# Lead-in of layer 1's cross attention restructured, expert weights loaded ahead, and nine layer norms cut in halves, in a two-layer Perceiver kernel

### What does this kernel compute?

```python
x = x + L0_xattn(ln(x), ctx)      # one head, 1601 keys
x = x + L0_attn(ln(x))            # 16 heads, causal, 64 tokens
x = x + L0_ffn(ln(x))             # 8 experts, top 2, silu(x w1) * (x w3) @ w2
x = x + L1_xattn(ln(x), ctx, mask)   # 16 heads, cross attention, self attention, gelu FFN, three norms
x = x + L1_attn(ln(x))            # 16 heads, fake quantisation
x = x + L1_ffn(ln(x))             # 8 experts, top 2, relu
# in L1_xattn:
k = ctx @ ck_w + ck_b; v = ctx @ cv_w + cv_b; q = x @ cq_w + cq_b
probs = softmax(q k^T / sqrt(8) + mask)
```

### What was edited?

Slot -2 is gone. Keys and values of batch 0 are made between the self attention of layer 0 and its expert block, with their own context buffer, and stacked while the experts run. The constant rows of the stacks come from a small DRAM tensor by DMA in place of full-size ScalarE copies, and matmuls contract over 100 rows in place of 128. The queries are projected, split and stacked in two halves of tokens, of which the first begins inside the last expert's steps. The two whole memsets of the value areas become memsets of half their columns, one before the experts and one after. Expert weights 0 and 1 of both blocks are loaded and split ahead of the layer norm before their block. All nine layer norms are done in two halves of four tiles.

```diff
+        def ln_statistics(r, part, src):
+            a, b = ln_parts(r)[part]
+            for t in range(a, b):
+                V.bn_stats(stats_all[:, t, :], src[:, t, :]).then_inc(ln_stats, 1)
...
+        def ln_all_vector(r, src, dst):
+            for part in range(len(ln_parts(r))):
+                ln_statistics(r, part, src)
+            for part in range(len(ln_parts(r))):
+                ln_normalise(r, part, src, dst)
...
         def ln_all_gpsimd(r):
-            G.wait_ge(ln_var, r + 1)
-            G.tensor_tensor(rstd_all[:, :], var_all[:, :], minus_half.broadcast_to([128, PAIRS]), ALU.pow).then_inc(ln_rstd, 1)
+            for part, (a, b) in enumerate(ln_parts(r)):
+                G.wait_ge(ln_var, ln_count(r, part))
+                G.tensor_tensor(rstd_all[:, a:b], var_all[:, a:b], minus_half.broadcast_to([128, b - a]), ALU.pow).then_inc(ln_rstd, 1)
...
         def transpose_tensor(r, src, normalised=None):
             for h in range(2):
+                if normalised is not None:
+                    T.wait_ge(ln_xn, PAIRS * normalised + 4 * h + 4)
...
         def slots(eng, slot):
-            for n in (-2, -1, 0, 1):
+            for n in (-1, 0, 1):
...
# SyncE
-            heads_done(sp, "a0")
-            moe_sync(sp, "e0", (...))
+            at(sp, "ca_p", "pc", 5)
+            moe_sync(sp, "e0", experts0, (0, 1))
...
+            stack_queries(0, [(g, k) for g in range(4) for k in range(3) if (g + k) % 2 == 0])
+            sp.wait_ge(P["e0_v"].sem, P["e0_v"].n)
+            rows(KS[1], 0, 2, KPAD)
+            stack_queries(1, [(g, k) for g in range(4) for k in range(3)])
...
-            heads_done(sp, "a2")
-            moe_sync(sp, "e1", (...))
+            at(sp, "l1_p", "cy")
+            moe_sync(sp, "e1", (...), range(EXPERTS))
# GpSimd
             attn_gpsimd("a0")
+            moe_gpsimd("e0", True, (0, 1))
...
+            heads_done(nc.gpsimd, "a0")
+            G.memset(VA[0][:, :, :, 16:32], 1.0).then_inc(consts_ready, 1)
             ln_all_gpsimd(2)
-            moe_gpsimd("e0", True)
-            g.wait_ge(P["e0_v"].sem, P["e0_v"].n)
-            G.memset(VA[0], 1.0).then_inc(consts_ready, 1)
-            G.memset(VA[1], 1.0).then_inc(consts_ready, 1)
...
             attn_gpsimd("a1")
+            moe_gpsimd("e1", False, (0, 1))
# TensorE
             attn_tensor("a0", 1, ...)
+            pe.wait_ge(ctxT_loaded[0], 16)
+            for c, (c0, cw) in enumerate(CHUNKS):
+                P["keys_p"].done(mm(bank(2 + c, cw), W["L1_xattn_ck_w"][:, :], first_ctx[:, c0:c0 + cw]), f"k{c}")
+            for g, (k0, k) in enumerate(TG):
+                ...
+                P["vals_p"].done(last, f"v{g}")
+            transpose_tensor(2, u_all, 2)
...
+            moe_tensor("e0", True, {(2 * EXPERTS - 1, "y1"): lambda: transpose_half(0, u_all, 3 * PAIRS + 4)})
+            queries_projected(0)
+            transpose_half(1, u_all, 4 * PAIRS)
+            queries_projected(1)
...
# VectorE
+            moe_vector("e0", True, {(n_last - 1, "y"): first_half_summed, (n_last, FC - 1): first_half_normalised})
+            ln_statistics(3, 1, x)
+            queries_split(0)
+            ln_normalise(3, 1, x, u_all)
+            copy_half(3, 1)
+            queries_split(1)
```

More of the change, by code:

```diff
@@ L51, in value, with build @@
         return i * self.n + self.at[step]
-def build(nc, A, out, scratch, mask_parts):
+def build(nc, A, out, scratch, mask_parts, fixed_rows):
     ctx = ExitStack()
@@ L133, in build @@
         kh = sb("kh", [128, KPAD], F32R)
+        with nc.sbuf_tensor("keys_low", [128, KPAD], F32) as keys_low:
+            pass
         kl = sb("kl", [128, KPAD], F32R)
@@ L175, in build @@
         b1 = sb("b1", [128, 2, FC])
-        g_act = P0[:, 0:1024].rearrange("p (a n) -> p a n", a=2)
+        g_act = early[:, 0:1024].rearrange("p (a n) -> p a n", a=2)
         hidT = [a.rearrange("p (c n) -> p c n", c=FC)
@@ L181, in build @@
         split_x = [q[:, :] for q in QB]
-        split_w = [[[QS[:, 2 * j + k, 512 * part:512 * part + 512] for part in range(2)] for k in range(2)] for j in range(2)]
+        KS1_flat = KS[1].rearrange("p g k -> p (g k)")
+        split_w = [[[KS1_flat[:, 1024 * (2 * j + k) + 512 * part:1024 * (2 * j + k) + 512 * part + 512] for part in range(2)]
+                    for k in range(2)] for j in range(2)]
+        first_ctx = transposed1[:, :, :].rearrange("p g k -> p (g k)")[:, 4096:4096 + KEYS]
+        first_keys = keys_low[:, 0:KEYS]
         one = consts[:, C_ONE:C_ONE + 1]
@@ L207, in build @@
         Y_all = PT[:, 0, :].rearrange("p (t d) -> p t d", t=PAIRS)
-        WiT = early[:, 0:384].rearrange("p (c n) -> p c n", c=3)
-        WoT = early[:, 384:512]
+        WiT = early[:, 2304:2688].rearrange("p (c n) -> p c n", c=3)
+        WoT = early[:, 2688:2816]
         xmax = sb("xmax", [128, 3])
@@ L261, in mm, with ln_parts, ln_count @@
             return T.matmul(o, l, r, start=start, stop=stop, **k)
-        def ln_all_vector(r, src, dst):
-            for t in range(PAIRS):
+        def ln_parts(r):
+            return ((0, 4), (4, 8)) if r in HALVED else ((0, 8),)
+        def ln_count(r, part):
+            return sum(len(ln_parts(i)) for i in range(r)) + part + 1
+        def ln_statistics(r, part, src):
+            a, b = ln_parts(r)[part]
+            for t in range(a, b):
                 V.bn_stats(stats_all[:, t, :], src[:, t, :]).then_inc(ln_stats, 1)
-            V.wait_ge(ln_stats, 2 * PAIRS * r + PAIRS)
-            for t in range(PAIRS):
+            V.wait_ge(ln_stats, 2 * PAIRS * r + 2 * a + (b - a))
+            for t in range(a, b):
@@ L269, in ln_all_vector @@
                 V.bn_aggr(mv_all[:, t, :], stats_all[:, t, :]).then_inc(ln_stats, 1)
[L270 to L273, removed]
+            V.wait_ge(ln_stats, 2 * PAIRS * r + 2 * b)
+            V.tensor_scalar(var_all[:, a:b].unsqueeze(2), mv_all[:, a:b, 1:2], EPS, None, ALU.add).then_inc(ln_var, 1)
@@ L274, in ln_all_vector, with ln_normalise @@
+        def ln_normalise(r, part, src, dst):
+            a, b = ln_parts(r)[part]
+            V.wait_ge(ln_rstd, ln_count(r, part))
+            for t in range(a, b):
                 V.tensor_scalar(dst[:, t, :], src[:, t, :], mv_all[:, t, 0:1], rstd_all[:, t:t + 1],
                                 ALU.subtract, ALU.mult).then_inc(ln_xn, 1)
+        def ln_all_vector(r, src, dst):
[3 more added lines that the diff above has]
+                ln_normalise(r, part, src, dst)
@@ L282, in transpose_vector, with transpose_half @@
         def transpose_vector(r):
             for h in range(2):
-                V.wait_ge(ln_T, 2 * r + h + 1)
-                V.tensor_copy(xT_all[:, 512 * h:512 * h + 512], bank(6 + h)).then_inc(ln_xT, 1)
-        def transpose_tensor(r, src):
+                copy_half(r, h)
+        def transpose_half(h, src, normalised):
+            T.wait_ge(ln_xn, normalised)
+            for t in range(4):
+                last = T.transpose(PS[:, 512 * (6 + h) + 128 * t:512 * (6 + h) + 128 * t + 128], src[:, 4 * h + t, :], ident)
+            last.then_inc(ln_T, 1)
@@ L532, in route_vector @@
             vdone(V.tensor_tensor(tok_w[:, :, :], tok_w[:, :, :], hot[:, :, :], ALU.add), st + "_v", "w")
+        HALVED = range(9)
         CH = range(FC)
@@ L556, in moe_progress, with moe_gpsimd @@
             P[name + "_q"] = sem(name + "_added")
-        def moe_gpsimd(name, gated):
-            for e in range(EXPERTS):
+        def moe_gpsimd(name, gated, experts):
+            for e in experts:
                 j = e % 2
@@ L588, in moe_load, with moe_sync @@
                 dma(b1[:, j, :], B1[e].rearrange("(c p) -> p c", p=128))
-        def moe_sync(sp, name, srcs):
-            for e in range(EXPERTS):
+        def moe_sync(sp, name, srcs, experts):
+            for e in experts:
                 if e >= 2:
@@ L713, in build @@
         progress("q3_p", ["q0", "q1"])
-        progress("q3_v", ["qf0", "qf1", "qh", "ql"])
+        progress("q3_v", [f"{w}{h}" for h in range(2) for w in ("qf", "qh", "ql")])
         CS = range(len(CHUNKS))
@@ L751, in build @@
         ctxT_loaded = [sem(f"ctxT_loaded{q}") for q in range(2)]
-        qs_stacked = sem("qs_stacked")
+        qs_stacked = [sem(f"qs_stacked{h}") for h in range(2)]
+        pads_blanked = sem("pads_blanked")
+        rows_made, rows_saved, rows_loaded = sem("rows_made"), sem("rows_saved"), sem("rows_loaded")
         ks_stacked = [[sem(f"ks_stacked{h}{g}") for g in range(4)] for h in range(2)]
@@ L823, in present @@
                 return not (c and n > 13)
+            if item[0] == "v":
+                return not (c and (n < 0 or n > 14))
             return not (c and (n < -1 or n > 14))
@@ L844, in bank7_free @@
                 m = n - 1
-                if isinstance(n, int) and m < -2:
+                if isinstance(n, int) and m < -1:
                     return
@@ L947, in _ @@
+            at(sp, "ca_p", "pc", 6)
```

(122 more changed lines are left out.)

95 lines of the change are left out of this document (57 added, 38 removed).

### What did one profiled run look like?

The page is one execution under the profiler, slowest core; times in us unless marked ns, Lnnn a source line. Parts: engine busy times, 40 slices in busy tenths (PEclk is TensorE's granted clock), DMA queues, the critical chain, the costliest instruction groups (busy, mean ns, idle before and its releaser), DMA issues.

```text
span 1234.2 us, 24027 instructions
## 1 busy us (share of the span) xinstructions
PE 1022.8 (83%) x9486; PEld 759.7 (62%) x9486; DVE 651.9 (53%) x1302; ACT 494.8 (40%) x654; POOL 345.9 (28%) x360
## 2 busy tenths in 40 slices
PE   4998684999983799999999999999757633828998
PEld 3676454888861476767777776677535421527897
DVE  3445567444342556666666666666166368655111
ACT  1444153222220156666565665665515101402443
POOL 0200213112203434444444444443131012110110
PEclk9999795999995799999999999999979766957999
DMA  8786001010302554444444444433000000010211
GB/s 251 183 281 258 1 2 51 27 52 27 105 1 51 135 123 118 113 115 119 114 114 113 108 109 121 122 84 83 2 1 2 0 1 0 2 34 1 52 35 35
DMA packets 54250, 96.95 MB, mean 79 GB/s; under 512 B 15704, under 2 KB 31856, under 8 KB 54176
## 3 DMA queue, kind: packets, MB, share of 16 engines
q1 hardware_dynamic: 54176, 95.90, 28.6%
HBM read 40.97 MB, written 13.84 MB: 44 GB/s over the span
## 4 chain that ended last, share of the span: by engine, by line
PE 74%; DVE 14%; ACT 5%; POOL 3%; DMA 2%; issue 2%; SPq 1%; DVEq 0%; ACTq 0%; POOLq 0%
PE PS L261 68%; PE PS L1209 2%; DVE u_all L274 2%; ACT PT L1174 1%; PE PS L353 1%; PE PS L291 1%; POOL rstd_all L280 1%; ACT work_area L403 1%; DVE stats_all L266 1%; PE PS L1242 1%; DVE work_area L452 1%; DVE smax L451 1%; DMA early<-in_ctx 1%; SPq L957 1%; DVE ctxT L274 1%
## 5 line engine op out<-in xcount | busy, mean ns | idle before, releaser
L1583 DVE TENSOR_REDUCE mx<-PS 128x1 f32<-128x512 f32 (+2 forms) x416 | 256.7, 665 | 162.3 <-PE PS L261 161.9
L1174 ACT ACTIVATE PT<-PS 128x1024 f32<-128x1024 f32 (+1 forms) x208 | 210.6, 1021 | 61.5 <-PE PS L261 60.2
L261 PE MATMUL PS<-QB,KS 128*128 128x256 f32 (+1 forms) x832 | 160.7, 319 | 0.3 <-DMA QB<-nml 0.3
L261 PE MATMUL PS<-QB,QS 128*128 128x512 f32 x576 | 150.9, 411 | 1.1 <-POOL QS L568 0.7
L261 PE MATMUL PS<-KS,QM 128*128 128x512 f32 (+1 forms) x512 | 142.8, 379 | 6.5 <-DMA KS<-kl 5.1
L261 PEld LDWEIGHTS PS<-QB,KS 128*128 128x128 f32 (+1 forms) x832 | 115.2, 186 | 35.4 <-issue 24.8
L261 PEld LDWEIGHTS PS<-QB,QS 128*128 128x128 f32 x576 | 106.2, 193 | 32.5 <-DVE PT L653 5.9
L661 DVE SCALAR_TENSOR_TENSOR x<-PS,tok_w,x 128x128 f32<-128x128 f32 x128 | 36.0, 344 | 119.5 <-PE PS L261 119.5
L261 PEld LDWEIGHTS PS<-KS,QM 128*128 128x128 f32 x512 | 80.3, 192 | 26.0 <-issue 13.0
L291 PE MATMUL PS<-consts,u_all 128*128 128x128 f32 x64 | 15.6, 426 | 90.6 <-DVE u_all L274 70.0
L261 PEld LDWEIGHTS PS<-expert_area,work_area 128*128 128x128 f32 (+2 forms) x1000 | 78.8, 171 | 16.5 <-ACT work_area L406 12.0
(11 more groups left out here) (253 smaller groups left out, 1527.5 us busy)
## 6 DMA issues: line engine op xcount, KB each, us to landing
KS<-kh SPq DMA_DIRECT2D x128, 128.0 KB, 2.4
ctxT<-context_transposed SPq DMA_DIRECT2D x16, 800.5 KB, 4.4
context_transposed<-transposed SPq DMA_DIRECT2D x14, 800.5 KB, 10.1
KS<-kh SPq DMA_DIRECT2D x128, 72.1 KB, 2.1
KS<-kl SPq DMA_DIRECT2D x64, 128.0 KB, 2.4
context<-in_ctx SPq DMA_DIRECT2D x8, 768.0 KB
expert_area<-in_L_ffn_experts_w SPq DMA_DIRECT2D x24, 256.0 KB, 3.1
KS<-kl SPq DMA_DIRECT2D x64, 72.1 KB, 2.1
```

Source lines behind the costliest of these rows:

```text
L261: return T.matmul(o, l, r, start=start, stop=stop, **k)
L1174: P["exp_a"].done(S.activation(PT[0:rows, par, :], PS[0:rows, 1024 + 1024 * par:2048 + 1024 * par], ACT.Exp), f"e{k}")
L1583: P["max_v"].done(V.reduce_max(mx[:, p:p + len(parts), c:c + 1], bank(bk, cw * len(parts)).rearrange("q (p k) -> q p k", k=cw), AX), f"m{m}")
```

### What were the times without the change?

| what | value |
|---|---|
| median of 3 runs | 1239.29 us (1234.77 to 1239.86) |
| the profiled execution's own time | 1236.02 us |
| its span | 1234.2 us |
| PE, DVE, ACT, POOL busy | 1022.8, 651.9, 494.8, 345.9 us |
| chain that ended last, by engine | PE 74%, DVE 14%, ACT 5%, POOL 3%, DMA 2% |
| first attention block ends (last residual addition) | 191.1 us |
| layer 0's experts end | 367.3 us |
| first slot with scores begins | 435.3 us |
| granted clock: 219 to 366 us, 395 to 407.5 us, 435.3 to 464.1 us | 1.00, 0.50, 1.00 |
| a power of eight columns on POOL, in the chain | 1.60 us |

### What happened to the run time?

The kernel now needs 3.6% less time.

| what | before | after |
|---|---|---|
| median, us | 1239.57 (4 runs) | 1193.76 (4 runs) |
| ratio | 1 | 0.9636, 95% interval 0.9606 to 0.9666 |
| profiled execution, its own time, us | 1236.02 | 1194.38 |
| its span, us | 1234.2 | 1192.5 |
| PE, DVE, ACT, POOL busy, us | 1022.8, 651.9, 494.8, 345.9 | 1025.2, 646.4, 479.6, 351.1 |

What follows compares the result with a forecast made beforehand. The prediction took the kernel to be bound by latency where the change acts, engine handing to engine, TensorE at about half clock. Savings of 28 + 2 + 3.6 + 10, about 44 us, gave 1195 us, range 1183 to 1210.

Steps and rivals of the forecast that it cites:

- 30 for the lead-in: Between the experts' last addition and the first slot with scores: 28 us before the first maximum plus 2 us in the remaining slot.
- 13.6 for the other two together: Layer norms: 3.6 us from the disturbance gone in the last norm plus 10 us from halving norms.
- a saving of 28 us: Experts' last addition to first maximum: 38 us before, about 10 after, as memsets, first norm half and batch 0's keys leave.
- the forecast had all memsets gone from this path: Before the first maximum: memsets leave; only second norm half (4 us), transposes, copy and projection (4) and one spread (2) stay.
- loses only the values: a saving of 2: Lead-in's remaining slot, 30.3 us: still makes batch 0's maxima and batch 1's keys, loses only the values, saving 2 us.
- priced at 15 us: Behind the first self attention: batch 0's keys and values cost TensorE some 15 us at half clock, in an equally long gap.
- zero was forecast: Norm behind the first self attention: 7 us saved (normalisations 9.42 against 2.15 us undisturbed) is eaten by the new matmuls.
- 3.6 us were forecast from the disturbance: Last layer norm: GpSimd's weight splits no longer disturb the normalisations, 5.79 against 2.15 us, saving 3.6 us.
- 2 from halving it: Halving a norm hides one power and half of the transposes, about 2 us in each of three norms.
- 10 us were forecast: Halved layer norms: about 2 us in three norms and 1 us in four others, 10 us together.

### Why the prediction held in the sum and not in its parts

The forecast was 1195 us, 44 us less than before; 1193.76 us were measured, 45.8 less. The main causes are three, and kernels that undid them put a size on each, by their ratios to the kernel before on the same chip. The restructured lead-in gives 19 us (uncertain by 3): with eight layer norms whole again and the first experts' weights split behind the norms again, which leaves little but the lead-in, the kernel took 1218.2 us. With the norms alone whole again it took 1206.3 us, which puts 15 us on the halved norms, and with the splits alone put back 1205.6 us, 14 us; each of these is uncertain by 4 to 5 us. The forecast had 30 for the lead-in and 13.6 for the other two together, which are worth 26. That the sum came within 2 us is luck in good part: one error was 11 us too high, the other 12 too low.

- **From the experts' last addition to the first maximum, a saving of 28 us was forecast and 22.9 found (37.8 us before, 14.9 after).** The mechanism was right: with only the stacking DMAs of batch 0's keys put back behind the experts the first maximum came 12.5 us later and the kernel took 1207.9 us, 14.1 more. The missing 5 us are mostly two waits which the sum left out. The DMA of the constant rows was issued behind six of the queries' stacking DMAs, landed 4.0 us later at 371.2 us, and the spread of the queries waited for it; with that DMA issued first the maximum came after 12.4 us. Then TensorE waited for a memset of 1.43 us behind the spread, though the forecast had all memsets gone from this path.
- **For the slot of the lead-in that is left, a saving of 2 us was forecast and none found (29.2 us before, 29.3 after).** The step that failed is "loses only the values: a saving of 2", that matmuls taken out shorten the slot. TensorE ran 48 records in the first 14.9 us before and 20 in 14.7 us after, busy 13.8 and 13.5 us, at a granted clock of 0.71 and 0.50. Five filler matmuls ahead of the slot lifted the clock to 0.85 for a moment, it was 0.50 again from 380 us on, and the slot took 28.7 us. Whether the lower clock is what kept the slot long is not shown.
- **Keys and values of batch 0 behind the first self attention were priced at 15 us and set against the norm that gets faster: zero was forecast, 8.0 us were gained (24.9 to 17.0 from the end of the attention to the experts' first long run of matmuls).** This is the step that failed most. The price is the mean record times the number of records, 6 of 892 ns and 26 of 332 ns. Records overlap, and the same rows give the busy time: 9.6 us for the twelve long key records of two batches and 4.2 us for 24 value records of one, so with the short last tiles (1.0 us for four key records, 0.4 for two value records) some 10 us for one batch and not 15. The rest is the clock. Most key matmuls of batch 0 ran at a granted 0.50 and the stretch of the value matmuls at 0.80; where they were moved to TensorE had just been working, the clock was 0.98, and both were done in 6.1 us, before the norm beside them. So the norm's saving stood whole. Of the 8 us 2.7 were lost in the experts, whose first 14.9 us ran at 0.80 where the first 12 had run at 1.00. With the norms whole and the splits put back, the moved matmuls cost 1.0 us in this stretch and 1.8 us in the experts.
- **For the last norm 3.6 us were forecast from the disturbance and 2 from halving it: right.** This norm with its transposes took 13.1 us, now 8.0. The prediction named GpSimd's splits as the cause. With these put back behind the norm, its eight normalisations took 5.77 us, 2.14 without them, and those ahead of the first expert block 5.97 us, 2.36 without them. The Trainium skill, SBUF — State Buffer, section "Who interferes with whom", says that VectorE shares one of its pairs of SBUF read and write ports with GpSimd: an instruction in a two-port mode, which `tensor_scalar` can enter, and a GpSimd instruction shut each other out until the one that came first has ended, and a VectorE instruction with two SBUF inputs contends with a GpSimd instruction that reads SBUF. The trace agrees: disturbed normalisations took 1.05 to 1.42 us each, the length of one split (1.04 or 1.26 us) and a little, and undisturbed ones 0.34. In which mode they ran no run here shows.
- **For halved norms 10 us were forecast; 15 were found by the ratios, uncertain by 5, and 12.5 by the medians.** So the forecast stands within the noise. A norm without transposes takes 5.2 us where it took 6.5; the one ahead of the quantised attention 8.4 where it took 10.5, with its transposes. The traces account for some 10 us in all, and not for the rest.
- **Given back, not forecast:** 0.8 us in the slots with scores, whose first 13.5 us ran at 0.91 where they had run at 1.00. With the lead-in changed alone this was 0.70, and 3 us.

What stays open: two runs with the same program up to there reach the end of the first self attention 2 us apart, and the clock in the first slot differed from trace to trace (0.70 to 0.92 with the new lead-in). With the constant rows issued first the first maximum came 2.4 us earlier and the kernel was not faster; in its trace 0.9 us went back in the slot, as a cast disturbed by GpSimd held VectorE, and 2.2 us in the slots behind it, which began at 0.72.

### What carries over to other kernels?

Take the price of work that is moved from the busy time of its group, not from the mean of overlapping records times their number (10 us against 15 here), and then at the clock of the place it goes to, not of the place it leaves (6.1 us). Do not count on a slot to get shorter because matmuls leave it: here 28 records went, the granted clock was lower, and the slot stayed as long. Look at every norm, cast and product on VectorE for a GpSimd instruction beside it, and expect that a split which is moved disturbs the next thing it lands on. When DMAs of one queue are issued 0.6 us apart, put first the one that the longest chain waits for, and look whether the time gained is still there at the end: here 2.4 us were not.

### What did the runs show of the hardware?

- A power of GpSimd over four columns took 1.03 us, over eight 1.64 us: halving it costs 0.4 us in all, and the first half of it runs beside VectorE's statistics of the second.
- Some short VectorE instructions took as long as the GpSimd instruction beside them: a product of 128 x 16 elements with two inputs in SBUF took 1.24 us beside a split of 1.28, and 0.18 alone. A cast of 512 columns took 3.31 us beside a spread of 1.89 and a memset of 1.49, and 0.43 alone.
- TensorE's clock stayed at its lower level, 1.2 GHz (granted 0.50), for 10 us in which the trace has it busy for 9.6 us, with single maxima whose bank is handed over by a reduction of 0.70 us. The Trainium skill, TensorE: Matmul & The Clock Gate, section "HAM oscillation — how this bites in real kernels", describes a kernel in which waits between bursts let the clock fall, so that each burst begins at the lower level. In this case's traces the first 13.5 us behind such a handing over ran at 0.91 in the changed kernel and at 0.70 with the lead-in alone, which agrees, but at 1.00 in the kernel before.
